# K, V and Q2 of a graph network as plain fp32 products on 32-column tiles, Q and K2 with 64-column weight tiles

## The diff under test

K, V and Q2 use a new `tiled` product: per chunk, the 96 activation columns stand as three tiles of 32 columns, one for each group of 32 output rows, and stream the first 768 weight columns in plain fp32; a fourth tile, on output partitions 96 to 127, stands for each group of rows in turn and streams the last 256. Their weights are not split, and h0T and qT get no rounded copies. The result, with its last quarter on partitions 96 to 127, is copied to `ev` and turned by `transpose_tiled`. Q and K2 keep the weight standing, as two tiles of 64 columns for each 128. The split ring has 9 chunks in place of 10.

```diff
-RAW, RING = 5, 10
+RAW, RING = 5, 9
-WHOLE = [*range(BEFORE[Q], BEFORE[K]), *range(BEFORE[K2], BEFORE[V2])]
+WHOLE = [*range(BEFORE[Q], BEFORE[V2])]
@@ whole
-                        ins = t.matmul(psum[b][:, n % HC * N:(n % HC + 1) * N],
-                                       raw[:, u % RAW, c, n * P:(n + 1) * P], wide[:, k, :], start=False, stop=last)
+                        for lo in (0, P // 2):
+                            col = n * P + lo
+                            ins = t.matmul(psum[b][lo:lo + P // 2, n % HC * N:(n % HC + 1) * N],
+                                           raw[:, u % RAW, c, col:col + P // 2], tile[:, k, :], start=False, stop=last)
@@ new
+            def tiled(i, name, tile, begin=0, end=KC, tail=1):
+                banks = [FILL[i, j][0] for j in range(2)]
+                def block(k, j):
+                    u, c = divmod(BEFORE[i] + k, 2)
+                    w = raw[:, u % RAW, c, :]
+                    left, right = ((0, HB), (HB, MAIN))[j]
+                    for r in range(NG):
+                        rows = slice(r * RG, (r + 1) * RG)
+                        settle(t.matmul(psum[banks[j]][rows, 0:right - left], tile[:, k, rows], w[:, left:right],
+                                        start=k == 0, stop=k == KC - 1))
+                    for q, r in enumerate(((0, 1), (2,))[j]):
+                        ins = t.matmul(psum[banks[j]][N:P, q * SIDE:(q + 1) * SIDE],
+                                       tile[:, k, r * RG:(r + 1) * RG], w[:, MAIN:D],
+                                       start=k == 0 and q == 0, stop=k == KC - 1 and (j == 1 or q == 1))
+                    return ins
...
+                for k in range(begin, end):
...
+                    for j in range(2):
+                        ins = block(k, j)
...
+            def transpose_tiled(name, tile, j):
+                b = refill((name, j))
+                for k in range(j * HC, min(j * HC + HC, MAIN // P)):
+                    c = k % HC
+                    ins = t.transpose(psum[b][:, c * N:(c + 1) * N], tile[0:N, k * P:(k + 1) * P], ident[:, :])
+                for k in range(max(j * HC, MAIN // P), j * HC + HC):
+                    c = k % HC
+                    for r in range(NG):
+                        col = r * SIDE + k * P - MAIN
+                        ins = t.transpose(psum[b][:, c * N + r * RG:c * N + (r + 1) * RG], tile[N:P, col:col + P],
+                                          ident_p[N:P, N:P])
@@ TensorE's program
-            whole(Q, "h0T")
-            product(K, 0, "h0T", end=2, last=False, opens=True)
+            whole(Q, "h0T", h0T)
+            tiled(K, "h0T", h0T, 0, 2)
...
@@ ScalarE's and VectorE's programs
-            weights_hi(BEFORE[K] + 8)
-            wide_hi("qT", 1)
-            weights_hi(BEFORE[V] + 4)
...
-            weights_lo(BEFORE[V] + 8)
...
```

More of the change, by code:

```diff
@@ L13 @@
 HC = KC // 2
+RG = 32
+NG = N // RG
+MAIN = 768
+SIDE = D - MAIN
 TW = HC * N
@@ L29 @@
 CHUNKS = 2 * UNITS
+TILED = (K, V, Q2)
 BEFORE = {i: 2 * u for i, u in FIRST_UNIT.items()}
-WHOLE = [*range(BEFORE[Q], BEFORE[K]), *range(BEFORE[K2], BEFORE[V2])]
+WHOLE = [*range(BEFORE[Q], BEFORE[V2])]
 SPLIT = [g for g in range(CHUNKS) if g not in WHOLE]
@@ L59 @@
 for _j in range(2):
-    FILL["qT", _j] = FILL[Q, _j]
-    FILL["k2T", _j] = FILL[K2, _j]
+    for _name, _i in (("qT", Q), ("k2T", K2)):
+        FILL[_name, _j] = FILL[_i, _j]
 WARM = 13
@@ L67 @@
 KEYED = [(0, 5), (5, 9), (9, 13)]
-ACT_HI = ["h0T", "qT", "vT", "headsT", "mean1T", "h1T", "hiddenT", "mean2T", "h2T", "h3T", "gT"]
+ACT_HI = ["vT", "headsT", "mean1T", "h1T", "hiddenT", "mean2T", "h2T", "h3T", "gT"]
 HI_COUNT = {}
@@ L72 @@
         HI_COUNT[_name, _j] = len(HI_COUNT) + 1
-FROM_SBUF = {("h0T", 0): 1, ("h0T", 1): 2, ("qT", 0): 3, ("qT", 1): 4, ("vT", 0): 5, ("vT", 1): 6}
+FROM_SBUF = {("vT", 0): 1, ("vT", 1): 2}
 PACKED = 3 * EC + 5 * KC + 4
@@ L93, in gnn_kernel @@
         h = sb("h", [N, D])
-        ev = sb("ev", [N, 2, D])
+        ev = sb("ev", [P, 2, D])
         a_hi = sb("a_hi", [P, 3, KC, N], f32r)
         a_lo = sb("a_lo", [P, 3, KC, N], f32r)
-        qk = sb("qk", [P, 2, KC, N])
-        q2T, k2T = qk[:, 0], qk[:, 1]
+        turned = sb("turned", [P, 4, KC, N])
+        h0T, qT, kT, vT = (turned[:, n] for n in range(4))
+        q2T, k2T = h0T, qT
         late = sb("late", [P, 2 * H * N + D])
@@ L107, in gnn_kernel @@
         rows_b = h[0:2, 0:EPAD // 2].bitcast(bf16)
-        wide, wide_v = qk[:, 1], qk[:, 0]
         same = sb("same", [P, EC, P], bf16)
@@ L320, in copy_out @@
                     b = wait_full((i, j))
-                    a.activation(ev[:, i % 2, j * HB:j * HB + cols], psum[b][0:N, 0:cols], func)\
-                        .then_inc(drained[b], 1)
+                    if i in TILED:
+                        width = (HB, MAIN - HB)[j]
+                        a.activation(ev[:, i % 2, j * HB:j * HB + width], psum[b][:, 0:width], func)\
+                            .then_inc(drained[b], 1)
+                    else:
+                        a.activation(ev[0:N, i % 2, j * HB:j * HB + cols], psum[b][0:N, 0:cols], func)\
+                            .then_inc(drained[b], 1)
             def acts_hi(name, slot, halves=(0, 1), k=HC):
@@ L328, in acts_hi, with wide_hi @@
                     a.activation(a_hi[:, slot, j * HC:j * HC + k, :], tview(b, k=k), ACT.Copy).then_inc(act_hi, 1)
-            def wide_hi(name, slot, tile=wide):
+            def wide_hi(name, slot, tile):
                 for j in range(2):
@@ L349, in _ @@
             b = wait_full(("h0T", 0))
-            a.activation(wide[:, tcols(0), :], tview(b), ACT.Relu).then_inc(drained[b], 1)
-            wide_hi("h0T", 0)
+            a.activation(h0T[:, tcols(0), :], tview(b), ACT.Relu).then_inc(drained[b], 1)
             act.wait_ge(sel_f_ready, 1)
             a.activation(sel[:, :, :], sel_f, ACT.Copy).then_inc(sel_ready, 1)
+            wait_full(("h0T", 1))
             act.wait_ge(rows_loaded, 16)
@@ L357, in _ @@
             a.activation(b_parts[:, :], b_raw, ACT.Copy).then_inc(bias_hi, 1)
-            weights_hi(BEFORE[K] + 8)
-            wide_hi("qT", 1)
-            weights_hi(BEFORE[V] + 4)
+            act.wait_ge(bias_lo, 1)
             copy_out(K)
-            weights_hi(BEFORE[Q2] + 5)
             copy_out(V)
-            weights_hi(BEFORE[Q2] + 8)
             act.wait_ge(packed_loaded, 16)
@@ L369, in _ @@
             step(a.activation(ews[:, 2, :], ews[:, 1, :], ACT.Ln, bias=1.0))
-            wide_hi("vT", 0, wide_v)
+            wide_hi("vT", 0, vT)
             copy_out(Q2)
@@ L446, in copy_out @@
                 b = wait_full((i, j))
-                v.tensor_copy(ev[:, i % 2, hcols(j)], psum[b][0:N, :]).then_inc(drained[b], 1)
+                v.tensor_copy(ev[0:N, i % 2, hcols(j)], psum[b][0:N, :]).then_inc(drained[b], 1)
             def acts_lo(name, slot, halves=(0, 1), k=HC):
@@ L456, in acts_lo, with wide_low @@
                         .then_inc(drained[b], 1)
-            def wide_low(name, slot, tile=wide):
+            def wide_low(name, slot, tile):
                 for j in range(2):
@@ L522, in _ @@
             b = wait_full(("h0T", 1))
-            v.tensor_scalar(wide[:, tcols(1), :], tview(b), 0.0, None, ALU.max).then_inc(drained[b], 1)
-            wide_low("h0T", 0)
+            v.tensor_scalar(h0T[:, tcols(1), :], tview(b), 0.0, None, ALU.max).then_inc(drained[b], 1)
             def mark_same(name, p):
@@ L543, in _ @@
                 .then_inc(bias_lo, 1)
-            weights_lo(BEFORE[K] + 2)
             dve.wait_ge(packed_loaded, 16)
-            dve.wait_ge(wide_lo, 2)
-            biased_out("qT", Q, wide)
-            weights_lo(BEFORE[K] + 8)
+            biased_out("qT", Q, qT)
             mark_same("eqA", 0)
             mark_same("eqA", 1)
-            weights_lo(BEFORE[V] + 1)
             mark_same("eqB", 2)
             mark_same("eqB", 3)
-            weights_lo(BEFORE[V] + 2)
-            wide_low("qT", 1)
-            weights_lo(BEFORE[V] + 4)
             b = wait_full(("voids", 0))
@@ L566, in _ @@
                 .then_inc(keys_ready, 1)
-            weights_lo(BEFORE[Q2] + 2)
-            dve.wait_ge(wide_lo, 4)
-            biased_out("kT", K, wide)
+            biased_out("kT", K, kT)
             def last_keys(name, p):
@@ L576, in last_keys @@
                                 op=ALU.max).then_inc(drained[b], 1)
-            weights_lo(BEFORE[Q2] + 6)
             last_keys("keyA", 0)
@@ L581, in _ @@
             last_keys("keyB", 2)
-            weights_lo(BEFORE[Q2] + 8)
             for p in range(3):
@@ L594, in _ @@
             step(v.tensor_copy(kind[:, :], kind_i[:, 1, :]))
-            biased_out("vT", V, wide_v)
+            biased_out("vT", V, vT)
             dve.wait_ge(no_edge_ready, 1)
@@ L601, in _ @@
             step(v.tensor_reduce(out=mask[:, :], in_=mterm[:, :, :].rearrange("p k d -> p d k"), axis=AX.X, op=ALU.add))
-            wide_low("vT", 0, wide_v)
```

(70 more changed lines are left out.)

## What the kernel has to compute

```python
q = x @ wq.T + bq            # Q       x: 96x1024, every w: 1024x1024, fp32
k = x @ wk.T + bk            # K
v = x @ wv.T + bv            # V
q2 = (q @ wiq.T + biq).reshape(N, H, D).transpose(1, 0, 2)   # Q2
k2 = (k @ wik.T + bik).reshape(N, H, D).transpose(1, 0, 2)   # K2
v2 = (v @ wiv.T + biv).reshape(N, H, D).transpose(1, 0, 2)   # V2
scores = jnp.einsum('hnd,hmd->hnm', q2, k2) * scale + mask[None]
attn = jax.nn.softmax(scores, axis=-1)
out = jnp.einsum('hnm,hmd->hnd', attn, v2)
return out.transpose(1, 0, 2).reshape(N, OUT_F) @ wo.T + bo
```

## Where the time went without the edit

| what | before |
|---|---|
| median time (range), 3 runs | 193.06 us (192.18 to 194.67) |
| profiled execution: time, span | 192.76 us, 191.0 us |
| TensorE matmul busy | 182.6 us (96%) |
| VectorE busy | 153.3 us (80%) |
| ScalarE busy | 119.5 us (63%) |
| DMA moved | 53.59 MB, mean 281 GB/s |
| granted TensorE clock | 1.000 |

### One profiled run, no edit

The page is one execution under the profiler, slowest core; times in us unless marked ns, Lnnn a source line. Parts: engine busy times, 40 slices in busy tenths (PEclk is TensorE's granted clock), DMA queues, the critical chain, the costliest instruction groups (busy, mean ns, idle before and its releaser), DMA issues.

```text
span 191.0 us, 2899 instructions
## 1 busy us (share of the span) xinstructions
PE 182.6 (96%) x1068; PEld 134.8 (71%) x1068; DVE 153.3 (80%) x210; ACT 119.5 (63%) x173; POOL 8.9 (5%) x28
## 2 busy tenths in 40 slices
PE   7699999999999999999999799999999999999983
PEld 3499955767776999777766287667776675766761
DVE  4545499999999469798799969999789984995731
ACT  3362488998863516579799089872499933791421
POOL 7820000000000000000000000000000000000000
PEclk9999999999999999999999999999999999999999
DMA  5999999999999077799649916899949999200002
GB/s 133 376 290 383 418 425 422 417 393 407 389 317 364 15 247 268 237 434 427 261 137 420 365 69 220 287 398 384 353 151 429 384 381 431 106 0 0 0 0 82
DMA packets 8600, 53.59 MB, mean 281 GB/s; under 512 B 1126, under 2 KB 1126, under 8 KB 2828
## 3 DMA queue, kind: packets, MB, share of 16 engines
q1 hardware_dynamic: 8588, 53.42, 73.3%
HBM read 53.03 MB, written 0.39 MB: 280 GB/s over the span
## 4 chain that ended last, share of the span: by engine, by line
PE 76%; DVE 11%; ACT 6%; DMA 5%; issue 1%; SPq 0%; DVEq 0%
PE bank L764 47%; PE bank L830 13%; DVE w_lo L437 7%; PE bank L865 4%; ACT late L376 3%; DMA raw<-in_weights 3%; DMA x<-in_x 2%; PE bank L854 2%; PE bank L1050 2%; PE bank L1033 1%; PE bank L741 1%; ACT w_hi L310 1%; PE bank L992 1%; DVE stats L477 1%; PE bank L729 1%
## 5 line engine op out<-in xcount | busy, mean ns | idle before, releaser
L437 DVE TENSOR_TENSOR w_lo<-raw,w_hi 128x1024 fp32r<-128x1024 f32 x84 | 97.8, 1219 | 5.5 <-ACT w_hi L310 5.1
L310 ACT ACTIVATE w_hi<-raw 128x1024 fp32r<-128x1024 f32 x84 | 82.8, 1050 | 20.2 <-DMA raw<-in_weights 20.1
L764 PE MATMUL bank<-w_hi,a_hi 128*96 128x512 f32 x160 | 53.4, 400 | 0.0
L764 PE MATMUL bank<-w_lo,a_hi 128*96 128x512 f32 x160 | 52.2, 393 | 0.0
L764 PE MATMUL bank<-w_hi,a_lo 128*96 128x512 f32 x160 | 50.6, 393 | 0.0
L764 PEld LDWEIGHTS bank<-w_hi,a_lo 128*96 128x96 f32 x160 | 25.8, 161 | 11.2
L764 PEld LDWEIGHTS bank<-w_lo,a_hi 128*96 128x96 f32 x160 | 25.8, 161 | 11.0
L764 PEld LDWEIGHTS bank<-w_hi,a_hi 128*96 128x96 f32 x160 | 24.8, 162 | 9.5 <-DVE w_lo L437 0.2
L830 PE MATMUL bank<-qk,raw 128*128 128x96 f32 x256 | 29.4, 275 | 0.0
L830 PEld LDWEIGHTS bank<-qk,raw 128*128 128x128 f32 x256 | 29.0, 192 | 0.3 <-ACT qk L350 0.2
L454 DVE TENSOR_TENSOR a_lo<-bank,a_hi 128x384 fp32r<-128x384 f32 (+1 forms) x15 | 7.9, 540 | 5.7 <-ACT a_hi L328 5.6
(11 more groups left out here) (155 smaller groups left out, 135.1 us busy)
## 6 DMA issues: line engine op xcount, KB each, us to landing
raw<-in_weights SPq DMA_DIRECT2D x45, 1024.0 KB, 6.3
raw<-in_weights SPq DMA_DIRECT2D x10, 512.0 KB, 9.5
x<-in_x SPq DMA_DIRECT2D x2, 192.0 KB, 3.4
out_x<-x SPq DMA_DIRECT2D x2, 192.0 KB, 2.1
ev<-in_biases SPq DMA_DIRECT2D x3, 48.0 KB
packed_i<-in_packed SPq DMA_DIRECT2D x1, 41.5 KB, 8.0
late<-in_edge_rows SPq DMA_DIRECT2D x1, 13.0 KB
```

Of the source, the lines that this page charges most:

```text
L310: a.activation(w_hi[:, s % RING, :], raw[:, u % RAW, c, :], ACT.Copy).then_inc(hi_ready, 1)
L437: v.tensor_tensor(w_lo[:, s % RING, :], raw[:, u % RAW, c, :], w_hi[:, s % RING, :].bitcast(f32), ALU.subtract).then_inc(raw_used[u % RAW], 1)
L764: return t.matmul(psum[banks[j]][0:N, :], lhs[:, slot, k, :], rhs[:, (s0 + k) % RING, hcols(j)], start=start, stop=stop)
```

## Timing with the edit

New time over old: 0.9888, so faster.

The kernel after the change takes 191.03 us (median of 12 runs, 190.24 to 191.90) against 193.03 us for the kernel before on the same chip: a ratio of 0.9888 with a 95% interval of 0.9865 to 0.9911. That is 2.0 us or 1.1% faster, inside the range that was forecast, but less than half of the 4.5 us. Some kernels had single executions that took over 1.5% longer than their fastest; ratios leave these out, medians don't.

A forecast was written before the change was run, and what follows sets the result against it. TensorE was taken to bound the kernel from 9 to 74 us, then V2's last load. Savings of 4.8 us (Q, K2) and about 3 us (three products), less 3.3 us, gave about 4.5 us: 188.5 us, range 184 to 202.

The forecast's parts named there:

- Q and K2 each save 2.4 us at the end: Products Q and K2: 64 pairs of 64-column tiles each, 37 ns saved per pair, about 2.4 us each, 4.8 in all.
- the path hands over from TensorE to V2's last load: After 74 us the chain passes from TensorE to V2's last load; TensorE savings ahead of it move the end.
- the splits taken off VectorE and ScalarE count for nothing: K, V and Q2: the dropped splits free engines that ended no wait there, so 0 us was counted.
- four 32-column tiles overlap with two passes each: Tiled products K, V, Q2: four tiles run side by side, 1.29 us per chunk, 10.3 us per product; called the weak step.
- a kernel of 220 us: Strongest other side: only two tiles run at once, 2.57 us per chunk, 20.6 us per product; no chance of its own.
- the three products save 3 us and give back 3.3: K, V and Q2 save about 3 us; 3.3 us estimated back for turning matmuls, tile-shape changes and imperfectly overlapping starts.

The follow-up runs named there:

- V2's splits halved: The full change with VectorE writing V2's remainders only for the left 512 of 1024 columns, the rest zeros; median 190.04 us, ratio 0.9822 to the kernel before.

## Review

### Why the prediction was right in direction and wrong in size

The kernel got faster by 2.0 us (193.03 to 191.03 us), not by the forecast 4.5, because the saving of the product K2 mostly ran into a new wait. With 64-column tiles TensorE needs about 2.8 us less for K2 (2.2 us net of the dearer turning of Q2's result in the same stretch), but between the end of Q2 and the first masked scores, the stretch in which K2 lies, only 0.85 us was gained. K, V and Q2 are no longer split by VectorE, so a load slot (1 MB of weights) is given back only when TensorE has multiplied with it. V2's first weights wait for the slot of Q2's last: their load started 4.0 us before the end of Q2 and now starts 0.45 us after it, and they are taken up 5.2 us after the end of Q2 instead of 2.6. VectorE then splits V2 from 66.8 to 79.8 us without a gap, and the scores wait for it. That is shown by the run that gave the changed kernel a sixth load slot (paid for with one split slot): V2's first weights were taken up 3.0 us after Q2's end, VectorE stood waiting for the scores instead of the scores for it, the scores were masked 18.00 us after Q2's end instead of 19.4 (2.25 us less than before the change, near the forecast 2.4), and the kernel took 188.70 us, a ratio of 0.9759 (0.9728 to 0.9790) to the kernel before, against 0.9933 (0.9901 to 0.9965) with the same ring and five slots. Of the 2.2 us by which the gain of the profiled execution (2.3 us) fell short of 4.5, 1.5 lie in K2's stretch and 0.6 in Q's.

- **That Q and K2 each save 2.4 us at the end: this step failed, and for K2 most.** TensorE's part was even under-counted: a pair of 64-column tiles takes 174 ns (64 instructions in 2.79 us) where 188 ns were forecast and one 128-column tile took 225. But from Q2's end to the first masked scores only 0.85 us was gained. With K2 alone put back on 128 columns the kernel took 192.84 us, 1.6 us more than with the full change by the ratios, while TensorE needed 2.8 us more. Q with K's first two chunks (a chunk is 128 input rows of a weight) gained 1.76 us, since the loads end last there: the chain goes through them until 22.93 us. In four other kept executions with the same TensorE program up to there the gain was 1.6 to 2.8 us.
- **That the path hands over from TensorE to V2's last load, and that the splits taken off VectorE and ScalarE count for nothing: failed.** The prediction took the place of the handover from the old chain. The freed splits ended no wait on TensorE, but they had been giving load slots back early. With them gone the handover came at V2's first load, 13 us sooner (60.9 us instead of 74.0).
- **That four 32-column tiles overlap with two passes each: right.** A chunk takes 1.29 us, as forecast, against about 1.40 with three split terms; so the danger of a kernel of 220 us did not arise. One after the other, 3,072 streamed columns in two passes of 0.43 us for each 512 would be 5.16 us (an estimate from the fp32 matmuls of 512 columns before the change, two instructions 0.43 us apart), which is 4.0 times 1.29. The Trainium skill, "TensorE: Matmul & The Clock Gate", part 3 on packing small matmuls, lists a speedup of 2.38 for three column tiles. The trace, with four and long streams, is above it, at 4.0.
- **That the three products save 3 us and give back 3.3: right in the net.** From the first small matmuls of the edge counts, behind K's first two chunks, to Q2's end the time went from 35.79 to 36.05 us. 22 chunks saved about 0.1 us each, 2.4 us; turning cost 0.48 us more for each of two results, and each of eight changes of tile shape about 0.13 us (0.35 us for the first tiled step after other matmuls, 0.22 us for the next). The small matmuls that follow tiled ones took 0.5 us more in all. The 3.3 us were an estimate without rows, so that the net fits is partly luck. The Trainium skill, "TensorEngine Tiling (Array Packing)", section "Key Properties", says that changing the tiling mode drains the engine. The trace fits that, with 0.13 us more at a change; that it is a drain isn't shown.
- **What the parts are worth alone.** The tiled products alone made the kernel slower (194.36 us, ratio 1.0041, 1.0003 to 1.0078), the 64-column tiles alone 0.5% faster (0.9953, 0.9919 to 0.9986). Together they give 1.1%, more than the sum: with the tiles of 64 columns alone TensorE finished Q early and stood idle for 2.14 us until K's first chunks were split, and a tiled K needs no split. In the trace of the tiled products alone the chain goes through K2 and the load of V2's last weights, which took 7.55 us to land against 4.80 before the change; why isn't shown, so how much of that loss is the tiling's own is open.

What stays open: with five and six slots the kernels differ by 3.4 us by the ratios and by 1.4 in the profiled executions; where the longer executions with five slots spend the rest isn't shown. A hint: in the two kept traces of executions above 194 us (the tiled products alone; V2's splits halved) V2's loads took 5.8 to 9.2 us from issue to landing, against 4.7 to 5.6 us in the full change, and a load that lands late should cost less with one more slot in hand. No run tests this.

### What to carry to other kernels

An engine that works ahead of the bottleneck may be what gives buffers back: before taking its work away, ask who frees the slot afterwards, how much later, and which load waits for it. A path read from the old chain holds only up to where the change moves the handover; follow the stage behind it again with every engine's own work added up. Two halves of a change can be worth more together than alone when one removes the wait that the other runs into. And one profiled execution shows how one execution went: compare the loads' landing times before a difference between two traces is put down to the edit.

### What the runs showed of the hardware

- Four tiles of 32 columns with plain fp32, each in two passes, ran side by side: 1.29 us for a chunk that would take 5.16 us in a row (an estimate from 0.43 us for each pass of 512 columns). Before the change only pairs could be seen.
- With 64-column tiles the 96-column fp32 matmuls took 174 ns for 128 output rows instead of 225.
- After 2.14 us without work TensorE's granted clock stood at 0.50 of full speed (1.2 GHz) in the two microseconds from 24 to 26 us and at 0.66 in the next two; at 28 us it was at 1.0 again. That was in the kernel with 64-column tiles alone.
- A load of 1 MB took a different time from issue to landing in different executions: V2's four took 4.7 to 5.6 us in the full change, 4.7 to 5.3 us with K2 alone put back on 128 columns, and 5.8 to 7.6 us in the trace of the tiled products alone, which has the same program from K on as the run before it. The reason isn't shown.
